# Score operands of the first attention padded to 128 rows, cleared on the pool engine, with a new order of pieces

### What is the reference?

```python
x = x + tanh(g_xattn[0]) * xattn0(layernorm(x), ctx, mask)   # the change acts here
x = x + tanh(g_ffn[0])   * moe(layernorm(x))                 # 8 experts and a shared one, top 2
x = x + tanh(g_xattn[1]) * deformable(ctx, ctx, layernorm(x))
x = x + tanh(g_ffn[1])   * one_of_eight_linears(layernorm(x))

# xattn0
q = heads(tgt @ Wq + bq) / sqrt(8);  k = heads(memory @ Wk + bk);  v = heads(memory @ Wv + bv)
scores = where(mask, -1e18, einsum('bhqd,bhkd->bhqk', q, k))
ctx = einsum('bhqk,bhkd->bhqd', softmax(scores), v)
return merge(ctx) @ Wo + bo
```

### What does the change do?

The operands of the score matmuls and of the mask's tail become 128 rows high. The pool engine clears `mbR0`, `QAf` and the parts of `OHA` that batch 1 uses; for batches 2 and 3 it clears rows 32 to 64 of `QAf` again, which hold the old maxima, and the query parts are loaded after that. `ident4` is zero beyond the 26 tail rows. `ORDER` is a new list. In batch 1 it has `A0b.1` after `F1.0.1.1` and `A1.1.0` after `F1.0.3.1`; before, they stood after `F1.0.1.2` and `F1.0.4.1`.

```diff
-    K.0 A0a.0 A0b.0 K.1 P.0 V.0 A1.0.0-1 T.0.0 A1.0.2 T.1.1 S.0 T.0.1 S.1-2 A1.0.3 T.2.0 A2.0 A3.0.0.0-4
-    F1.0.3.0-3 F1.0.4.0-1 A1.1.0-3 A2.1 F1.0.4.2-3 F1.0.5.0-2 A3.1.0.0-4 A3.1.1.0-1 A4a.1.0 A3.1.1.2-3
+    A0a.0 P.0 K.0 A0b.0 K.1 A1.0.0 V.0 A1.0.1 T.0.0 A1.0.2 T.1.1 T.2.0 T.3.0 S.0 T.0.1 S.1 A1.0.3 A2.0 S.2
+    F0e.0 F1.0.3.0-1 A1.1.0 F1.0.3.2 A1.1.1-2 F1.0.3.3 A1.1.3 F1.0.4.0 A2.1 F1.0.4.1-3 F1.0.5.0-2 A3.1.0.0-4
...
-        KA0 = sb("KA0", [QM, H, S2], BF16)
+        KA0 = sb("KA0", [128, H, S2], BF16)
-        mbR0 = sb("mbR0", [KT, S], BF16)
-        ident4 = sb("ident4", [KT, 4, 32], BF16)
+        mbR0 = sb("mbR0", [128, S], BF16)
+        ident4 = sb("ident4", [128, 4, 32], BF16)
-        QA1 = OHf[0:QM, 0:n0].rearrange("p (h q) -> p h q", h=H)
-        KA1 = OHf[0:QM, n0:n1].rearrange("p (h k) -> p h k", h=H)
+        QA1 = OHf[:, 0:n0].rearrange("p (h q) -> p h q", h=H)
+        KA1 = OHf[:, n0:n1].rearrange("p (h k) -> p h k", h=H)
-        QA0 = QAf[0:QM].bitcast(BF16).rearrange("p (h q) -> p h q", h=H)
+        QA0 = QAf[:].bitcast(BF16).rearrange("p (h q) -> p h q", h=H)
...
# SyncE, before the query parts are loaded
+                    if b != 1:
+                        sp.wait_ge(qa_clear, max(b, 1))
+                    else:
+                        sp.wait_ge(pre_pool, 3)
...
# pool engine
             inverse_root(0)
+            step(pool.memset(mbR0[:], 0.0))
+            pool.memset(QAf[:], 0.0).then_inc(qa_clear, 1)
+            pool.wait_ge(qa_clear, 1)
...
-            pool.memset(KA1, 1.0).then_inc(pre_pool, 1)
-            for n in range(1, 4 * B):
-                inverse_root(n)
+            pool.nop().then_inc(pre_pool, 1)
+            step(pool.memset(KA1, 1.0))
+            step(pool.memset(OHf[:, n1 + NT * S2 + S:n1 + NT * S2 + 2 * S], 0.0))
+            step(pool.memset(OHA[:].bitcast(F32)[:, 0:n0 // 2], 0.0))
+            pool.nop().then_inc(pre_pool, 1)
+            for piece in schedule:
+                kind, b = piece[0], piece[1]
+                if piece in norm_at and norm_at[piece]:
+                    inverse_root(norm_at[piece])
+                elif kind == "A0b" and b >= 2:
+                    pool.wait_ge(st_ready, past[b])
+                    pool.wait_ge(rstd_ready, sum(n in norm_at for n in schedule[:schedule.index(piece)]))
+                    pool.memset(QAf[32:64], 0.0).then_inc(qa_clear, 1)
+                    pool.wait_ge(qa_clear, b)
...
# TensorE, A1
-                            last = pe.matmul(o[:, k, :], QA[0:QR, h, t * 128:(t + 1) * 128],
-                                             KA[0:QR, h, :], start=False, stop=(k == n - 1))
+                            last = pe.matmul(o[:, k, :], QA[:, h, t * 128:(t + 1) * 128],
+                                             KA[:, h, :], start=False, stop=(k == n - 1))
...
# VectorE
-            dve.tensor_copy(ident4[:], ident[0:KT, 0:32].unsqueeze(1).broadcast_to((KT, 4, 32)))
+            dve.tensor_tensor(ident4[:], ident[:, 0:32].unsqueeze(1).broadcast_to((128, 4, 32)),
+                              cst[:, C_VALID:C_VALID + 1].unsqueeze(2).broadcast_to((128, 4, 32)), ALU.mult)
...
+    consts[:, C_VALID] = row < KT
```

More of the change, by code:

```diff
@@ L41 @@
 FB = 2
-C_ID, C_K0, C_KR, C_LOC, C_REF, C_RANK, C_TAIL, C_N = 0, 128, 129, 130, 134, 214, 222, 223
+C_ID, C_K0, C_KR, C_LOC, C_REF, C_RANK, C_TAIL, C_VALID, C_N = 0, 128, 129, 130, 134, 214, 222, 223, 224
 ORDER = """
-    K.0 A0a.0 A0b.0 K.1 P.0 V.0 A1.0.0-1 T.0.0 A1.0.2 T.1.1 S.0 T.0.1 S.1-2 A1.0.3 T.2.0 A2.0 A3.0.0.0-4
-    T.3.0 A3.0.1.0-1 A4a.0.0 A3.0.1.2-3 A4b.0.0 W.0 A3.0.1.4 A3.0.2.0-1 A4a.0.1 A3.0.2.2-3 A4b.0.1 A3.0.2.4
-    A3.0.3.0-1 A4a.0.2 A3.0.3.2-3 A4b.0.2 T.1.0 A3.0.3.4 A4a.0.3 A4b.0.3 A5a.0 A5b.0 F0a.0 F0b.0 F0c.0 F0g.0
-    T.3.1 F0h.0 F1.0.0.0-3 F1.0.1.0 F0d.0 F1.0.1.1 A0a.1 F1.0.1.2 A0b.1 F1.0.1.3 T.2.1 F1.0.2.0-3 F0e.0
-    F1.0.3.0-3 F1.0.4.0-1 A1.1.0-3 A2.1 F1.0.4.2-3 F1.0.5.0-2 A3.1.0.0-4 A3.1.1.0-1 A4a.1.0 A3.1.1.2-3
[L62 to L83, removed]
@@ new lines @@
+    A0a.0 P.0 K.0 A0b.0 K.1 A1.0.0 V.0 A1.0.1 T.0.0 A1.0.2 T.1.1 T.2.0 T.3.0 S.0 T.0.1 S.1 A1.0.3 A2.0 S.2
+    A3.0.0.0-4 T.1.0 A3.0.1.0-1 A4a.0.0 A3.0.1.2-3 A4b.0.0 A3.0.1.4 W.0 A3.0.2.0-1 A4a.0.1 A3.0.2.2-3 A4b.0.1
+    A3.0.2.4 A3.0.3.0-1 A4a.0.2 A3.0.3.2-3 A4b.0.2 A3.0.3.4 A4a.0.3 A4b.0.3 A5a.0 A5b.0 F0a.0 F0b.0 F0c.0
+    F0g.0 T.3.1 F0h.0 F1.0.0.0-1 F0d.0 F1.0.0.2-3 F1.0.1.0 A0a.1 F1.0.1.1 A0b.1 T.2.1 F1.0.1.2-3 F1.0.2.0-3
+    F0e.0 F1.0.3.0-1 A1.1.0 F1.0.3.2 A1.1.1-2 F1.0.3.3 A1.1.3 F1.0.4.0 A2.1 F1.0.4.1-3 F1.0.5.0-2 A3.1.0.0-4
@@ new lines @@
+    A3.1.1.0 F1.0.5.3 A3.1.1.1 A4a.1.0 A3.1.1.2-3 A4b.1.0 A3.1.1.4 A3.1.2.0-1 A4a.1.1 A3.1.2.2-3 A4b.1.1
+    A3.1.2.4 A3.1.3.0-1 A4a.1.2 A3.1.3.2-3 A4b.1.2 A3.1.3.4 F1.0.6.0-1 A4a.1.3 A4b.1.3 F1.0.6.2-3 F1.0.7.0
+    A5a.1 A5b.1 F1.0.7.1-3 F0a.1 F1.0.8.0-3 F0b.1 F0c.1 F1.0.9.0-3 F0g.1 F2.0 F1.1.0.0-3 F1.1.1.0-2 G0a.0
+    G0b.0 F0h.1 F0d.1 A0a.2 A0b.2 F1.1.1.3 F1.1.2.0 G0c.0 F1.1.2.1-3 F0e.1 G0d.0 F1.1.3.0-3 F1.1.4.0-3 G0e.0
+    F1.1.5.0 G1.0.0-3 F1.1.5.1-3 G1.0.4 F1.1.6.0 G1.0.5 F1.1.6.1 G1.0.6-9 F1.1.6.2-3 F1.1.7.0 G1.0.10-11
@@ new lines @@
+    F1.1.7.1 G1.0.12 F1.1.7.2-3 G1.0.13-19 A1.2.0-3 A2.2 G2a.0 F1.1.8.0-1 G2b.0 G2c.0.0 A3.2.0.0-1 G2c.0.1-2
+    A3.2.0.2-4 A3.2.1.0-1 A4a.2.0 A3.2.1.2-3 A4b.2.0 A3.2.1.4 A3.2.2.0-1 G2c.0.3 G3a.0 G3b.0 A4a.2.1
+    A3.2.2.2-3 A4b.2.1 A3.2.2.4 A3.2.3.0-1 A4a.2.2 A3.2.3.2 G3c.0 A3.2.3.3 F1.1.8.2 A4b.2.2 A3.2.3.4 F1.1.8.3
+    G3d.0 A4a.2.3 F1.1.9.0 A4b.2.3 A5a.2 A5b.2 F1.1.9.1-3 F0a.2 F2.1 F0b.2 F0c.2 F0g.2 F1.2.0.0-3 F1.2.1.0
+    G0a.1 F1.2.1.1 F0h.2 F1.2.1.2-3 F0d.2 A0a.3 A0b.3 F1.2.2.0 G0b.1 G0c.1 G0d.1 F1.2.2.1-3 F0e.2 F1.2.3.0
@@ new lines @@
+    G0e.1 G1.1.0-3 F1.2.3.1 G1.1.4 F1.2.3.2 G1.1.5 F1.2.3.3 F1.2.4.0-1 G1.1.6-8 F1.2.4.2 G1.1.9 F1.2.4.3
+    F1.2.5.0 G1.1.10-13 F1.2.5.1-3 G1.1.14 F1.2.6.0-1 G1.1.15-19 F1.2.6.2-3 F1.2.7.0 A1.3.0-1 G2a.1 F1.2.7.1
+    A1.3.2-3 A2.3 G2b.1 G2c.1.0 F1.2.7.2-3 F1.2.8.0-3 A3.3.0.0-3 G2c.1.1 A3.3.0.4 A3.3.1.0-1 G2c.1.2 A4a.3.0
+    G2c.1.3 F1.2.9.0 G3a.1 A3.3.1.2-3 A4b.3.0 A3.3.1.4 G3b.1 A3.3.2.0 F1.2.9.1-2 A3.3.2.1 A4a.3.1 G3c.1
+    A3.3.2.2-3 A4b.3.1 A3.3.2.4 A3.3.3.0 G3d.1 A3.3.3.1 A4a.3.2 A3.3.3.2 F1.2.9.3 F2.2 A3.3.3.3 A4b.3.2
@@ new lines @@
+    A3.3.3.4 A4a.3.3 A4b.3.3 A5a.3 A5b.3 F0a.3 F0b.3 F0c.3 F1.3.0.0-3 G0a.2 G0b.2 F0g.3 F1.3.1.0 F0h.3 G0c.2
+    F1.3.1.1-3 F1.3.2.0-2 F0d.3 F1.3.2.3 G0d.2 F0e.3 F1.3.3.0-3 F1.3.4.0-3 F1.3.5.0-2 G0e.2 G1.2.0 F1.3.5.3
+    G1.2.1-4 F1.3.6.0-3 F1.3.7.0 G1.2.5-6 F1.3.7.1 G1.2.7-8 F1.3.7.2-3 G1.2.9 F1.3.8.0-1 G1.2.10 F1.3.8.2
+    G1.2.11 F1.3.8.3 F1.3.9.0-1 G1.2.12-13 F1.3.9.2-3 G1.2.14-15 F2.3 G1.2.16 G0a.3 G1.2.17 G0b.3 G1.2.18
+    G0c.3 G1.2.19 G2a.2 G2b.2 G0d.3 G2c.2.0-3 G0e.3 G1.3.0-3 G3a.2 G1.3.4 G3b.2 G1.3.5-7 G3c.2 G1.3.8-9 G3d.2
@@ L84 @@
+    G1.3.10-19 G2a.3 G2b.3 G2c.3.0-3 G3a.3 G3b.3 G3c.3 G3d.3
 """
@@ L200, in build @@
         n0, n1 = H * S, H * S + H * S2
-        QA1 = OHf[0:QM, 0:n0].rearrange("p (h q) -> p h q", h=H)
-        KA1 = OHf[0:QM, n0:n1].rearrange("p (h k) -> p h k", h=H)
+        QA1 = OHf[:, 0:n0].rearrange("p (h q) -> p h q", h=H)
+        KA1 = OHf[:, n0:n1].rearrange("p (h k) -> p h k", h=H)
         mb1 = OHf[:, n1:n1 + NT * S2].rearrange("p (t k) -> p t k", t=NT)
         mbM1 = OHf[0:KM, n1 + NT * S2:n1 + NT * S2 + S]
-        mbR1 = OHf[0:KT, n1 + NT * S2 + S:n1 + NT * S2 + 2 * S]
-        QA0 = QAf[0:QM].bitcast(BF16).rearrange("p (h q) -> p h q", h=H)
+        mbR1 = OHf[:, n1 + NT * S2 + S:n1 + NT * S2 + 2 * S]
+        QA0 = QAf[:].bitcast(BF16).rearrange("p (h q) -> p h q", h=H)
         KAs, QAs = ([x1 if n == 1 else x0 for n in range(B)] for x0, x1 in ((KA0[:], KA1), (QA0, QA1)))
@@ L308, in build @@
         qs_out = sem("qs_out")
+        qa_clear = sem("qa_clear")
         qa_in = sem("qa_in")
@@ L1115, in _ @@
                 elif kind == "A0b":
-                    mb, mbM, mbR = mbs[b], mbMs[b], mbRs[b]
+                    mb, mbM, mbR = mbs[b], mbMs[b], mbRs[b][0:KT]
                     if past[b]:
                         dve.wait_ge(st_ready, past[b])
+                    if b == 0:
+                        dve.wait_ge(qa_clear, 1)
+                    elif b == 1:
+                        dve.wait_ge(pre_pool, 3)
                     dve.wait_ge(ld_mask, 48 * (b + 1))
```

### What does the profiler show before the change?

How to read it: one execution, slowest core, us unless ns; L and a number is a source line. 1 busy time by engine, 2 the same in 40 slices (tenths; PEclk the granted TensorE clock), 3 DMA queues, 4 the chain that set the end, 5 groups by cost and what they waited for, 6 DMA issues and landing times.

```text
span 896.0 us, 14572 instructions
## 1 busy us (share of the span) xinstructions
PE 651.9 (73%) x6026; PEld 428.9 (48%) x6036; DVE 476.0 (53%) x1131; ACT 247.0 (28%) x418; POOL 31.7 (4%) x47
## 2 busy tenths in 40 slices
PE   2185675979989479989967559999968999506623
PEld 1132123645267258844343449845435888405622
DVE  5557153635024635567635526666536364696584
ACT  0001151511555223303433203304414433201110
POOL 4300000000000000000000000000000000000000
PEclk9955586976899779976997859957967999858765
DMA  2591000220000277610000477600000865148610
GB/s 74 81 278 37 11 1 0 37 28 12 0 1 1 41 160 182 222 56 5 1 19 1 65 202 224 168 1 5 4 9 3 221 181 151 41 131 238 195 43 12
DMA packets 51009, 70.38 MB, mean 79 GB/s; under 512 B 11375, under 2 KB 39200, under 8 KB 50944
## 3 DMA queue, kind: packets, MB, share of 16 engines
q1 hardware_dynamic: 41452, 63.31, 27.3%
q10 hardware_dynamic: 9492, 6.14, 2.4%
HBM read 65.82 MB, written 3.62 MB: 77 GB/s over the span
## 4 chain that ended last, share of the span: by engine, by line
PE 56%; issue 13%; DVE 13%; DMA 8%; ACT 6%; POOL 3%; SPq 1%; POOLq 0%; ACTq 0%; DVEq 0%
PE DOWN L679 12%; PE UP L842 8%; PE RING L878 5%; PE RING L750 5%; PE RING L753 4%; PE RING L883 3%; PE MISC L644 2%; PE MISC L653 2%; PE SUM L666 2%; PE SUM L665 2%; DMA OHA<-scratch_q_parts 2%; PE RING L776 2%; DMA QAf<-scratch_q_parts 2%; PE RING L775 2%; DMA OHA<-scratch_positions 1%
## 5 line engine op out<-in xcount | busy, mean ns | idle before, releaser
L679 PEld LDWEIGHTS DOWN<-W,hT 128*128 128x128 f32 x1152 | 156.0, 199 | 24.6 <-ACT hT L600 4.0
L679 PE MATMUL DOWN<-W,hT 128*128 128x128 f32 x1152 | 157.8, 283 | 1.2 <-ACT hT L600 1.2
L600 ACT ACTIVATE hT<-UP,b 128x512 f32<-128x512 f32 x144 | 98.2, 687 | 170.6 <-PE UP L842 169.8
L842 PE MATMUL UP<-xnTf,W 128*128 128x512 f16 x432 | 126.5, 408 | 8.0 <-ACT hT L600 7.6
L878 PE MATMUL RING<-TAB,OHA 128*128 128x32 f16 x2560 | 77.9, 178 | 58.5 <-issue 37.6
L878 PEld LDWEIGHTS RING<-TAB,OHA 128*128 128x128 f16 x2560 | 74.2, 97 | 64.7 <-issue 44.4
L1140 DVE TENSOR_REDUCE nmax<-RING 128x3 f32<-128x462 f32 (+1 forms) x96 | 55.9, 585 | 46.6 <-PE RING L753 44.9
L626 ACT ACTIVATE GV<-RING 128x256 f32<-128x256 f32 x80 | 30.8, 384 | 160.4 <-PE RING L883 160.4
L972 DVE SCALAR_TENSOR_TENSOR acc<-DOWN,W,acc 128x128 f32<-128x128 f32 x128 | 36.0, 343 | 64.6 <-PE DOWN L679 64.1
L956 DVE TENSOR_SCALAR OHA<-OHA,cst 128x2048 f16<-128x2048 bf16 x80 | 59.7, 747 | 15.5 <-DMA OHA<-scratch_positions 14.9
L842 PEld LDWEIGHTS UP<-xnTf,W 128*128 128x128 f16 x432 | 42.7, 104 | 39.8 <-ACT hT L600 13.6
(11 more groups left out here) (295 smaller groups left out, 789.0 us busy)
## 6 DMA issues: line engine op xcount, KB each, us to landing
OHA<-scratch_positions SPq DMA_DIRECT2D x80, 512.0 KB, 5.5
OHA<-scratch_positions SPq DMA_DIRECT2D x64, 160.0 KB, 6.0
QAf<-scratch_q_parts SPq DMA_DIRECT2D x18, 128.0 KB
hT<-in_w ACTq DMA_DIRECT2D x3, 768.0 KB, 7.5
W<-in_w ACTq DMA_DIRECT2D x3, 768.0 KB
scratch_q_parts<-qs SPq DMA_DIRECT2D x4, 384.0 KB, 2.5
X<-in_x ACTq DMA_DIRECT2D x4, 256.0 KB, 4.7
out_x<-X SPq DMA_DIRECT2D x4, 256.0 KB, 2.4
```

The source lines that it names most:

```text
L600: act.activation(hT[:, i % HS, :], UP[:, i % 2, :], ACT.Silu, bias=b1[:, e, c:c + 1], scale=1.0 / W1SCALE).then_inc(h_ready, 1)
L679: last = pe.matmul(DOWN[:, n % 2, t * 128:(t + 1) * 128], hT[:, (k + c) % HS, t * 128:(t + 1) * 128], W2[:, e, c, :], start=(c == 0), stop ...
L842: last = pe.matmul(UP[:, i % 2, :], W1[:, pw, e, c * 128:(c + 1) * 128], xnTf[:, b % 2, px], start=(n == 0), stop=(n == 2))
```

### How fast was the old version?

| | |
|---|---|
| median of 3 runs | 895.31 us (892.1 to 903.84) |
| the profiled execution | 897.78 us, span 896.0 us, mean granted clock 0.797 |
| TensorE / VectorE / ScalarE / pool busy | 73% / 53% / 28% / 4% |
| chain of waits | TensorE 56%, issue 13%, VectorE 13%, DMA 8% |
| fill of `KA0` on the pool engine, L480 | 2.18 us |
| copy of batch 0's query parts into `QAf`, in the chain | 14.05 us |

### Did it help?

Run time went down by 5.0%.

The kernel after takes 854.75 us, median of 4 runs (849.26 to 855.97); the kernel before took 896.66 us beside it. The ratio is 0.9496, interval 0.9447 to 0.9544, so 5.0% faster. That is some 45 us of 895; the two medians lie 42 us apart. 23 us were forecast. The profiled execution is the fastest of the four, 849.26 us; its span is 847.1 us, 48.9 us less than that of the profiled execution before.

The account below looks back on a forecast made before the run. TensorE at half clock was taken to pace the score stage, with VectorE the first pass's limit at full clock. The terms 21 + 3 + 6 - 5 - 2 = 23 us took 895 to 872 us, between 853 and 893.

Parts of the forecast that it names:

- The clock follows the rows: TensorE's score matmuls: granted clock follows the rows a matmul feeds, so padding 48 and 51 rows to 128 restores 1.00.
- The rival, that the added rows would not lift the clock: Score stages: zero rows leave the clock at 0.50, only added waits remain, some 902 us; no chance of its own given.
- The first pass, 21 + 3 us: A1 scores: about 22 us fall to about 15, VectorE limiting; 21 us over batches 1 to 3, 3 in batch 0.
- The second pass, 6 us: A3 scores: limited by ScalarE's exponentials at full clock; 6 us allowed as gain over four batches.
- The padding as a whole: Both score passes and the clears: gains of 21 + 3 + 6 us, less 2 us for clearing.
- The new list, -5 us: Batch 1, query projection to A1: three expert pieces fewer, 2.0 us each, so up to 5 us of new wait.
- The clears, -2 us, the later ones free: Pool engine: clearing the query buffer before batch 0's keys costs 2 us, some hidden; later clears run beside expert work.

### Why was the prediction right on the rows and wrong on the order?

The main cause of the outcome is the granted clock of TensorE. The first pass of scores, on 48 rows, was held at 0.50 with the engine busy nearly throughout (21.79 of 22 us in batch 1), and the second, on 51 rows, in parts; with 128 rows, most of them zeros in the query operand against ones in the key operand, the same matmuls run at 1.00. With the padding alone, in the old list of pieces, the kernel was 2.8% faster (ratio 0.9722, 0.9678 to 0.9765), some 25 us. The second cause is the new list, which adds 2.3%, some 20 us, on top of the padding, though by itself it gives only 0.5% (ratio 0.9951), some 4 us. Some 16 of the 45 us therefore belong to neither alone: on top of the new list the padding is worth some 41 us. Together that is the measured 0.9496 (0.9447 to 0.9544).

- **The clock follows the rows: right for the first pass, only in part for the second.** The prediction took this from work of 128 rows at 1.00 next to work of 48 and 51 rows at 0.50. With the first pass alone back on 48 rows, the pass fell to 0.50 and the kernel took 884.28 us, ratio 0.9821. The rival, that the added rows would not lift the clock, is out. The zeros stand in one operand alone, though: score rows with zeros in both were not tried. For the second pass the prediction had read one window of 5 us: over the whole passes the kernel before was granted 0.68, 0.86, 0.89 and 1.00 in batches 0 to 3. Which matmuls between or before them kept the clock up was not isolated. The Trainium skill, in TensorE: Matmul & The Clock Gate, section "What's actually happening", has the clock set by how busy the engine has been recently. Here it was busy for 5.00 of 5.00 us at half clock in the 48-row passes, and the same matmuls padded to 128 rows had the full one, so the rows that it reads count too.
- **The first pass, 21 + 3 us: right in mechanism and size.** The pass was to fall from 22 to 15 us a batch, limited by VectorE's reductions. With the padding alone it went from 22.2 to 15.2 us in batch 2 (first to last matmul, 390.1 to 412.3 us against 376.5 to 391.7), and the four passes together from 107.2 to 83.4 us, 24 us as forecast. The reductions run back to back, 22 of them in 13.37 us. In the whole change, putting 48 rows back costs 3.3% or 29 us; 23.0 us of it lie within the four passes.
- **The second pass, 6 us: too small by half.** The prediction bounded the pass by ScalarE's exponentials, with no working for the 6. With the padding alone the four passes together took 127.5 us instead of 139.5, 12 us less; batches 0 and 1 gave 5.4 and 4.2 of it, and batch 3, which had been at 1.00 before, 0.7. Putting its 51 rows back costs the whole change 2.0% or some 18 us (870.84 us, ratio 0.9693). In the trace of that run the loss against the whole change has built up to 16.0 us at the end of the last second pass (625.8 against 609.8 us), and 14.7 us of it lie within the passes. Whether ScalarE sets their pace at full clock was not tested.
- **The padding as a whole: near in size, partly by luck.** 21 + 3 + 6 - 2 = 28 us were forecast without the term of the list, and 25 us were measured. But the passes alone gave 24 + 12 = 36 us. The old list lost some of it again where a batch's gather is prepared: before batch 0's gather the padded kernel took 50.9 us for work that had taken 45.0, and its lead fell from 30.0 us at the end of batch 3's second pass to 24.3 after the last preparations. The prediction had neither the larger gain nor the loss.
- **The new list, -5 us: this step failed.** The prediction read one place of the list, "in batch 1 three expert pieces fewer stand between the query projection and A1", made its wait the price of the whole reordering, and put what the list does everywhere else, and together with the padding, at nothing. That wait came: 8.5 us instead of 5.1. But on top of the padding the list gains some 20 us, mostly where a batch's gather is prepared and between the last second pass and the last gathers. There the old list leaves TensorE with short products and waits for VectorE: with the padding alone, it was busy for 15.63 of 27 us at a clock of 0.50, from 281 to 308 us; in the same window of the kernel after, for 24.35 us at 0.81. With the new order in three such stretches only, the kernel took 864.24 us, ratio 0.9596, 11 of the 20 us. In the first two of them the gain came back as waits of 15.4 and 18.0 us ahead of the gathers, whose positions were still on their way; the rest of the new list puts expert pieces there. Without the padding, the list gains too where batch 0's gather is prepared (39.5 us instead of 45.0), but it comes there 6.5 us late: batch 0's first pass, at the low clock, lasts 49.2 us instead of 37.8 in the new order. The later stretches were not taken apart in this way.
- **The clears, -2 us, the later ones free: right for the first, wrong in mechanism for the later.** The first pass of batch 0 starts 1.6 us later with the padding alone (49.5 against 47.9 us). The clears of batches 2 and 3 do not run freely beside VectorE: the four scalings of the norm take 4.25 us instead of 1.12 while a 3.50 us clear runs. With the padding alone, TensorE waits 5.16 us in place of 2.03 for batch 2's; in the new list, which has other work there, 0.8 us. On the whole time this is small: without them the trace ends 1 us earlier, and the medians (849.6 against 854.75 us, with overlapping intervals) leave up to some 5 us open.

The forecast of 872 us was too high because the list entered the sum with the wrong sign: 28 + 20 us off 895 would have been 847 us, and the ratio gives 0.9496 x 895.31 = 850.2 us, just under the forecast's range of 853 to 893.

### What carries over to other kernels?

Where TensorE is busy throughout at half clock in matmuls that use few rows, try filling the contraction to 128 rows, with zeros in at least one operand: here the matmuls streamed the same columns, and the clock was granted. Read the granted clock over a whole pass and in every batch first, for a window of 5 us can mislead. Then read the schedule again, for the stage that was made faster exposes other waits, and a list of work that is worth 0.5% before can be worth 2.3% after. A reordering is priced by comparing all points where the work passes between engines, not by the one wait that the diff makes visible.

### What did the runs show of the hardware?

Rows that add nothing to the result lift TensorE's granted clock here: stretches of batch 2's first pass were granted 0.50 at 48 rows and 1.00 at 128, of which 80 held zeros in the weights and ones in the streamed operand. In the second pass the ones stood in the weights and the zeros were streamed, and batch 1's stretch of 5 us had 0.50 on 51 rows and 1.00 on 128. Zeros in both operands, and anything between 51 and 128 rows, were not tried. Few rows do not always lose the clock: the second pass, on 51 rows, had a mean of 0.68 in batch 0 and 1.00 in batch 3 of the kernel before.

A clear on the pool engine holds VectorE's tensor-scalar from SBUF to SBUF for nearly its whole length: four such operations took 4.25 us beside a clear of 3.50 us and 1.12 us without it. By the Trainium skill, SBUF — State Buffer, section "Who interferes with whom", the two engines contend for a shared port pair when VectorE is in a mode that uses both of its ports, as a tensor-scalar can be, and one of them then holds the pair for a whole instruction. The trace agrees: 3.1 of the clear's 3.50 us came on top.
